# GNN and expert layers on one core: where the turned one-hots of edge sweeps 1 and 2 are made

## What was changed

In the first two edge sweeps ScalarE makes the turned one-hot of group g + 4 at the end of its work for group g, as relu(1 - |own code - byte|) in two instructions with a semaphore between them; the first four are made before the sweep. VectorE makes it there no more (in the third sweep it still does). The low parts of the second sweep are made in two halves, one before and one after the message two visits later, as in the first sweep already.

```diff
@@ -235,7 +235,7 @@
         s_tick = sem("s_tick")
         s_z = [sem(f"s_z{j}") for j in range(U)]
         s_dl = sem("s_dl"); s_local = sem("s_local"); s_lb = [sem(f"s_lb{j}") for j in range(NBUF // 2)]
-        s_S = sem("s_S"); s_apart = sem("s_apart"); s_ST = sem("s_ST"); s_er = sem("s_er"); s_pre = sem("s_pre")
+        s_S = sem("s_S"); s_apart = sem("s_apart"); s_st_apart = sem("s_st_apart"); s_ST = sem("s_ST"); s_er = sem("s_er"); s_pre = sem("s_pre")
         s_exp = sem("s_exp"); s_msg = sem("s_msg"); s_agg = sem("s_agg"); s_acc_free = [sem(f"s_acc_free{l}") for l in range(3)]
         s_sums = sem("s_sums"); s_sums_st = sem("s_sums_st")
 
@@ -839,7 +839,18 @@
                     nc.scalar.activation(S[:, jj, :, :], apart[:, :, :], ACT.Relu, scale=-1.0,
                                          bias=ones[:, 0:1]).then_inc(s_S, 1)
 
-                def body(i, last, first=False):
+                def turned(g, i, jj, used):
+
+                    act.wait_ge(s_lb[jj // 2], 16 * i + 16 * (uses(jj - jj % 2) * l + 1))
+                    if used:
+                        act.wait_ge(s_er, g + (NG * l + 1 - NBUF))
+                    nc.scalar.activation(ST_b[:, jj, :], local_b[:, jj, :], ACT.Abs, scale=-1.0,
+                                         bias=own_code[:, 0:1]).then_inc(s_st_apart, 1)
+                    act.wait_ge(s_st_apart, g + (NG * l + 1))
+                    nc.scalar.activation(ST_b[:, jj, :], ST_b[:, jj, :], ACT.Relu, scale=-1.0,
+                                         bias=ones[:, 0:1]).then_inc(s_ST, 1)
+
+                def body(i, last, first=False, left=NG):
                     groups = LAST_GROUPS if last else NBUF
                     for jj in range(groups):
                         g = NBUF * i + jj
@@ -850,16 +861,22 @@
                             close_blocks(g - 1)
                         if H > 1 and (not last or jj + 2 < groups):
                             one_hots(g + 2, (jj + 2) % NBUF)
+                        if H > 1 and left > NBUF + jj:
+                            turned(g + NBUF, i + 1, jj, True)
 
                 if H > 1:
+                    act.wait_ge(s_tables, 1)
                     for g in range(2):
                         one_hots(g, g)
+                    for g in range(NBUF):
+                        turned(g, 0, g, False)
                     lead_of_W(l + 1, K_ORDER[:-1])
                 weights(0, 0)
                 body(0, False, first=True)
-                with act.Fori(1, NI - 1) as i:
+                with act.Fori(1, NI - 2) as i:
                     body(i, False)
-                body(NI - 1, True)
+                body(NI - 2, False, left=NBUF + LAST_GROUPS)
+                body(NI - 1, True, left=LAST_GROUPS)
                 if l < 2:
                     make_finish(l + 1)(Block(0))
                 close_blocks(NG - 1)
@@ -1546,12 +1563,12 @@
                         dve.wait_ge(s_agg, G * g + (V * l + G))
                     for j in range(G):
                         behind = H > 1 and j >= 2 and jj * G + j - 2 in SPLIT[l]
-                        if behind and l == 0:
+                        if behind:
                             rest(g, i, jj, j - 2, 0)
                         message(g, i, jj, j)
                         if behind:
-                            rest(g, i, jj, j - 2, 1 if l == 0 else None)
-                        if j == 1 and turn_next:
+                            rest(g, i, jj, j - 2, 1)
+                        if H == 1 and j == 1 and turn_next:
                             turned(g + NBUF, i + 1, jj)
                         if steps and H > 1 and 1 <= j <= 2:
                             steps[j - 1]()
@@ -1572,9 +1589,8 @@
                     for jj in range(NBUF):
                         o = nc.vector.tensor_copy(columns(jj), iota_row[:, :])
                     dc.link(o)
-                for jj in range(NBUF - 1):
+                for jj in range(NBUF if H == 1 else 0):
                     turned(jj, 0, jj)
-                turned(NBUF - 1, 0, NBUF - 1)
                 if H > 1:
                     rest_of_W(l + 1, K_ORDER[:-1], 0)
                 if H == 1:
```

## The program it belongs to

```python
def _gat_layer(x, W, attn_l, attn_r, bias, src, dst, num_heads, head_dim, use_elu):
    z = (x @ W).reshape(N, num_heads, head_dim)
    el = jnp.sum(z * attn_l, axis=-1); er = jnp.sum(z * attn_r, axis=-1)
    e = jax.nn.leaky_relu(el[src] + er[dst], 0.2)
    m = jax.ops.segment_max(e, dst, num_segments=N)
    ex = jnp.exp(e - m[dst])
    alpha = ex / jax.ops.segment_sum(ex, dst, num_segments=N)[dst]
    out = jax.ops.segment_sum(alpha[:, :, None] * z[src], dst, num_segments=N) + z + bias
    ...
# layers of 12, 12 and 1 heads over 3125 nodes of 768 and 50000 edges sorted by dst, float32
x = x + three_gat_layers(layernorm(x))
x = x + top_2_of_8_experts(layernorm(x))
```

## Where the time went without the edit

| | |
|---|---|
| median of 3 runs | 2788.51 us (2784.93 to 2790.27) |
| the profiled execution | 2792.58 us, span 2790.9 us |
| PE busy (matmuls) | 2546.9 us, 91% |
| DVE (VectorE) busy | 2158.4 us, 77% |
| ACT (ScalarE) busy | 1242.0 us, 45% |
| POOL (GpSimd) busy | 1488.1 us, 53% |
| first edge sweep, second edge sweep | from about 262 to 815 us, from about 1020 to 1575 us |

### Profiler output for the unedited kernel

One profiled execution on the slowest core, in us unless ns is written; L12 is line 12 of the kernel. 1 busy time (PEld: TensorE's weight loads), 2 busy tenths in 40 slices (PEclk: granted clock), 3 DMA queues, 4 the chain that ended last, 5 costly groups with the idle time before them and its releaser, 6 DMA issues.

```text
span 2790.9 us, 53062 instructions
## 1 busy us (share of the span) xinstructions
PE 2546.9 (91%) x13226; PEld 1800.2 (65%) x13229; DVE 2158.4 (77%) x4457; ACT 1242.0 (45%) x2607; POOL 1488.1 (53%) x1528
## 2 busy tenths in 40 slices
PE   2997999999999979999999999799999998679998
PEld 1886666666668866666666688556565555467776
DVE  6776999999997769999999977577776776853332
ACT  1223666666654435666666544233333335511111
POOL 1003777777722147777777312477777772124443
PEclk9998999999999989999999999899999999879999
DMA  6445999999958889999999687899999999967776
GB/s 213 165 169 198 336 345 348 339 340 331 333 202 211 216 215 326 346 342 335 345 345 337 216 221 210 231 334 333 337 325 338 334 340 342 358 131 145 145 146 117
DMA packets 199342, 763.41 MB, mean 274 GB/s; under 512 B 41889, under 2 KB 58033, under 8 KB 198542
## 3 DMA queue, kind: packets, MB, share of 16 engines
q0 software_dynamic: 127632, 604.14, 66.3%
q1 hardware_dynamic: 53790, 108.21, 12.8%
q10 hardware_dynamic: 17760, 48.79, 4.4%
HBM read 640.01 MB, written 133.45 MB: 277 GB/s over the span
## 4 chain that ended last, share of the span: by engine, by line
PE 51%; DVE 21%; issue 8%; DMA 7%; POOL 6%; ACT 4%; SPq 2%; ACTq 1%; DVEq 1%; POOLq 0%
PE PS L1065 28%; DVE arena L1512 6%; PE PS L984 6%; PE PS L1188 5%; POOL arena L677 4%; PE PS L1177 4%; DMA arena<-table,src_k 4%; PE PS L986 3%; DVE parts L1530 2%; SPq L498 2%; PE PS L1161 1%; DVE arena L1349 1%; DVE arena L1381 1%; DVE arena L1371 1%; DVE arena L1370 1%
## 5 line engine op out<-in xcount | busy, mean ns | idle before, releaser
L677 POOL DMA_INDIRECT arena<-table,src_k x945 | 943.6, 998 | 309.1 <-issue 191.0
L1065 PE MATMUL PS<-arena,S 128*128 128x384 f32 (+1 forms) x1848 | 676.3, 500 | 4.6 <-DVE arena L1512 4.6
L1512 DVE TENSOR_TENSOR arena<-arena,PS 128x768 f32<-128x768 f32 x630 | 580.8, 947 | 0.9 <-ACT arena L827 0.9
L1065 PEld LDWEIGHTS PS<-arena,S 128*128 128x128 f32 x1848 | 341.8, 191 | 180.6 <-issue 14.5
L1065 PE MATMUL PS<-parts,S 128*128 128x384 f32 (+2 forms) x1332 | 332.3, 371 | 54.1 <-DVE parts L1530 28.7
L677 POOL DMA_INDIRECT W<-table,src_k x300 | 294.9, 983 | 92.6 <-issue 74.6
L623 POOL DMA_DIRECT2D table<-arena x75 | 41.5, 554 | 564.5 <-DVEq L1393 388.3
L1065 PE MATMUL PS<-arena,S_weighted 128*128 128x384 f32 (+1 forms) x840 | 307.7, 508 | 18.1 <-DVE S_weighted L1518 18.1
L1065 PEld LDWEIGHTS PS<-parts,S 128*128 128x128 f32 x1332 | 221.5, 189 | 97.2 <-issue 84.3
L835 ACT ACTIVATE apart<-iota_row,dst_k 128x128 f32<-128x128 f32 x830 | 260.3, 389 | 19.7 <-issue 9.1
L786 ACT ACTIVATE parts<-arena 128x780 fp32r<-128x780 f32 x168 | 142.6, 851 | 248.4 <-DVE arena L1512 240.5
(11 more groups left out here) (295 smaller groups left out, 4530.2 us busy)
## 6 DMA issues: line engine op xcount, KB each, us to landing
arena<-mixed SPq DMA_DIRECT2D x63, 384.0 KB, 3.6
table<-arena POOLq DMA_DIRECT2D x50, 396.0 KB, 3.2
local_b<-local SPq DMA_DIRECT2D x123, 160.0 KB
mixed<-sums ACTq DMA_DIRECT2D x50, 384.0 KB
arena<-table SPq DMA_DIRECT2D x50, 384.0 KB, 4.7
arena<-table,src_k POOLq DMA_INDIRECT x945, 5.7
table<-arena POOLq DMA_DIRECT2D x25, 384.5 KB, 4.6
out<-last_bias POOLq DMA_DIRECT2D x25, 384.0 KB, 6.3
```

Source lines behind the costliest of these rows:

```text
L677: nc.gpsimd.indirect_dma_start(edge_row(l, k % U)[:, 0:table_width(l)], None, table[l][:, :], bass.IndirectOffsetOnAxis(src_k[:, k:k + 1]. ...
L1065: o = nc.tensor.matmul(flat[:, bass.ds(bank + 512 * c, n)], onehot, row[:, c * HALF:c * HALF + n], start=False, stop=True, skip_group_chec ...
L1512: nc.vector.tensor_tensor(z, z, a, ALU.mult).then_inc(s_msg, 1)
```

## Expected

Each group was taken to last as long as the longer of VectorE and ScalarE, 6.65 us on average; 0.07 us more in 166 groups, 12 us, plus a little for halved low parts, gave 2803 us, range 2768 to 2834 us.

## On the chip

The edit cost 1.9% of the run time.

| | before | changed |
|---|---|---|
| median, measured side by side | 2788.32 us (2784.93 to 2790.27) | 2839.61 us (2837.91 to 2843.69) |
| ratio | 1 | 1.0187 (95% interval 1.017 to 1.0205) |
| span of the profiled execution | 2790.9 us | 2839.2 us |
| DVE / ACT busy over the span | 2158.4 / 1242.0 us | 2078.3 / 1490.1 us |
| first to last high part, first edge sweep | 542.6 us | 566.6 us |

The kernel is 51 us slower. The direction was forecast, the size was not: 2803 us, with a range up to 2834 us. VectorE is 80 us less busy, ScalarE 248 us more. From the first to the last high part the first sweep loses 24.0 us and the second 29.1 us: together all of the loss.

The account below looks back on a forecast made before the run.

Parts of the forecast that it names:

- the price of the new work: ScalarE's added work per group in the first two sweeps: two steps of 0.83 us each, 1.66 us.
- ScalarE's idle time: ScalarE looks idle a third of the time, but nearly all is waiting for the message, 1.88 us a group.
- the closes: Groups where ScalarE closes a block, 22 of 76: its work goes from 6.70 to 8.36 us; without a close 5.54.
- a group should take the longer of the two engines: 5.95 us: Groups of the first two sweeps: VectorE's 5.95 us in 71%, ScalarE's 8.36 us in 29%, 6.65 us on average.
- the 12 us that were forecast: Loss over both first sweeps: 0.07 us more in each of 166 groups, 12 us.
- the same 0.07 us: Added time per group, in each of 166 groups, from an average group of 6.65 us.
- add a little: Second sweep's halved low parts: one more VectorE instruction per split visit, a small cost with no figure given.
- the other side: VectorE's lead over TensorE absorbs late closes; both sweeps run at TensorE's pace, 2.65% sooner, 2760 us; faster: chance 0.30.

## Review

### Why the prediction was right in direction and wrong in size

**The main cause of the 51 us.** In the first two edge sweeps ScalarE makes, in one fixed order, the high parts that VectorE waits for, and 1.64 us of new work per group stands ahead of the next high part. ScalarE is late in two places: once in 20 visits, where two high parts are only 3 visits apart instead of 5 (visits 7 and 10), and at every closing of a node block. With the new work moved away from the first place, and not reduced, the kernel took 2794.8 us instead of 2839.6 (about 42 us less, as the kernel before ran 3 us faster on that occasion); with the new work left out in the groups that close a block it took 2776.7 us. VectorE's wait for high parts rose from 9.0 to 68.0 us in 500 us.

**Right: the price of the new work.** It was taken from a like ScalarE instruction as 2 x 0.83 us; the two steps measure 0.81 and 0.83 us. The Trainium skill (ScalarE: Activation LUTs, What ACT_TABLE_LOAD costs) gives 280 ns + 0.833 ns per element for an activation with a pointer bias, which makes an estimate of 813 ns for 640 elements; the trace agrees, with 813 and 828 ns.

**Right: ScalarE's idle time was no free time.** It was read as waits for the message ahead of each high part, 1.88 us a group, against 1.66 us of new work; it fell to 0.69 us a group (49.5 us over 72 groups) and VectorE began to wait instead. The Trainium skill (Perfetto Trace Analysis, Optimizing Scalar/DVE Operations) says that with a saturated VectorE offloading to ScalarE may make sense. Here VectorE was 97.6% busy and ScalarE 63.2% (500 to 600 us), and the change cost 51 us.

**Right: the closes.** Forecast were 2.41 us more in a group with a close than in one without, and measured are 2.37 us on average over the 22 closes of the middle of the first sweep (0.5 us before the change). They give back what the other groups gain, as was forecast.

**Wrong: "a group should take the longer of the two engines: 5.95 us" without a close.** That is ScalarE's work and VectorE's work averaged over groups. Measured are 24.96 us for four groups without a close, 6.24 us each. ScalarE's work for one group has to fit between two high parts, and these come 5, 3, 2, 5 and 5 visits apart. In the step of 3 visits ScalarE needs 4.95 us and VectorE 3.77 us; the idle 1.57 us in the step of 2 visits right behind cannot be used for it, as the order is fixed. With one one-hot moved into that idle time, four groups without a close take 23.82 us, 5.96 us each, which is the forecast term. So the mis-sized term is this one: 0.29 us in each of 166 groups, 48 us, of which the moved one-hot gave back about 42. (With the 12 us that were forecast anyway that is 60 for the measured 51. The first sweep's groups took 6.63 us before, and not the 6.58 that the count of groups in 500 us gave; and the groups at the ends of the sweeps lost next to nothing.)

The kernel with the moved one-hot is 9.8 us slower than before, near the 12 us that were forecast, but that is luck in part. From the first to the last high part its first sweep takes 544.0 us for 542.6 and its second 542.9 for 536.9; the forecast put the same 0.07 us on each group of both. With nothing but the low parts of the second sweep halved, that sweep takes 542.4 us, so the halves could account for its loss; but with the one-hot moved and these low parts whole again it took 544.0 us, so what is left there stays open.

**Wrong: the halved low parts "add a little".** In the kernel before, with nothing else changed, they add 5.1 us, and that while VectorE's turned one-hots became some 6 us cheaper in 400 us (616 ns each for 718). Beside the late ScalarE they carried about 19 us: with the low parts of the second sweep whole again the changed kernel took 2818.1 us, since a whole low part waits for its high part one message later and so can hide a lateness of up to one message, 0.95 us. The two mends are not additive: with the one-hot moved as well, whole low parts changed nothing that is clear of the noise (2794.3 for 2794.8 us). Each alone brings four groups without a close in the second sweep from 25.00 to 23.8 us, and both together do no more.

**Right: the other side was limited.** The faster way was bounded by TensorE's idle time, at 2760 us. Without any turned one-hots on either engine the kernel takes 2766.1 us, with TensorE 99.7% busy from 500 to 600 us. So the relief was worth about 19 us, and by difference ScalarE's new work cost some 70 us. The chance that a lead of VectorE over TensorE would absorb the late closes did not come in: TensorE's wait for low parts went from 12.0 to 28.7 us in 500 us.

Open: why the kernel with the one-hot moved and the low parts of the second sweep whole ends at 2794 us and not below 2790. VectorE's waits for gathered rows of 24.1 us in 400 us show in the second sweep then, but no run took them away. Open too: why the turned one-hot on VectorE takes less time beside halved low parts.

### What to carry to other kernels

The slack of an engine that hands over results in a fixed order cannot be read as an average, only between two hand-overs: list the hand-overs of one turn of the loop with their distances, and hold its work against the shortest one and against the rare long one (here a closing). Idle time that is a wait for the partner can be used only where it lies. A consumer that asks for a result one instruction later can hide a producer's lateness; here that was worth about 19 us while the producer was late at the short step, and nothing clear of the noise once it was not.

### What was not expected of the hardware

A second VectorE instruction for the low part costs in two ways. VectorE in the second sweep of the kernel before, where the low part is whole, and then with it in two halves and nothing else changed:

```profile
1306.15 1.81 DVE L1512 TENSOR_TENSOR arena<-arena,PS 128x768 f32<-128x768 f32 x2
1307.88 0.97 DVE L1530 TENSOR_TENSOR parts<-arena,parts 128x780 fp32r<-128x780 f32 x1
1308.76 1.81 DVE L1512 TENSOR_TENSOR arena<-arena,PS 128x768 f32<-128x768 f32 x2
```

```profile
1304.21 0.95 DVE L1512 TENSOR_TENSOR arena<-arena,PS 128x768 f32<-128x768 f32 x1
1305.17 0.56 DVE L1530 TENSOR_TENSOR parts<-arena,parts 128x384 fp32r<-128x384 f32 x1
1305.65 0.95 DVE L1512 TENSOR_TENSOR arena<-arena,PS 128x768 f32<-128x768 f32 x1
1306.51 0.57 DVE L1530 TENSOR_TENSOR parts<-arena,parts 128x396 fp32r<-128x396 f32 x1
1307.00 1.81 DVE L1512 TENSOR_TENSOR arena<-arena,PS 128x768 f32<-128x768 f32 x2
```

The records of neighbours overlap, so their sum (0.56 + 0.57 for 0.97) says 0.16 us more; from start to start the two halves take 0.48 + 0.49 us for 0.88, about 0.09 us more here and 0.07 us on average over 1120 to 1520 us. Besides, the first half starts 0.96 us after the message ahead of it, and a message otherwise gives way after 0.86 us: it starts 0.03 us (median) after ScalarE has ended the high part. That wait of about 0.09 us is too short to stand in the views of waits, where the shortest is 0.2 us, and it is there with no new work on ScalarE.

The Trainium skill (Perfetto Trace Analysis, Optimizing Scalar/DVE Operations) states about 60 ns of engine time for each VectorE instruction on SBUF and about twice that in profiled latency. The 0.07 us from start to start is near the first, the 0.16 us of the records somewhat more than the second. The kernel's 5.1 us (interval 2.8 to 8.4) for 104 split visits is no price of an instruction, as VectorE's turned one-hots became shorter in the same run.
